# A list scheduler that lays out the engines' queues twice, with a bank limit for two products

**Profiler page.** The page is one execution under the profiler, slowest core; times in us unless marked ns, Lnnn a source line. Parts: engine busy times, 40 slices in busy tenths (PEclk is TensorE's granted clock), DMA queues, the critical chain, the costliest instruction groups (busy, mean ns, idle before and its releaser), DMA issues.

```text
span 822.5 us, 17847 instructions; the slowest of 8 cores (809.5 to 822.5 us)
## 1 busy us (share of the span) xinstructions
PE 721.5 (88%) x5888; PEld 478.8 (58%) x5888; DVE 614.6 (75%) x1555; ACT 415.5 (51%) x899; POOL 191.8 (23%) x167
## 2 busy tenths in 40 slices
PE   3779978799988887888989989889999889989996
PEld 1234466677776665676767767667767655434432
DVE  3534774688787887886888887789887789976875
ACT  1122425766574744665665647667555555422222
POOL 0000001134205612551341133034133223210100
PEclk9899988999999999999999999999999999999999
DMA  8989959754615252343635421421326859298853
GB/s 239 321 238 327 275 184 249 189 73 91 80 33 111 45 90 83 61 72 53 104 52 69 55 60 53 67 82 45 69 38 144 153 119 192 53 229 188 220 169 141
DMA packets 121486, 105.14 MB, mean 128 GB/s; under 512 B 68926, under 2 KB 102261, under 8 KB 121014
## 3 DMA queue, kind: packets, MB, share of 16 engines
q1 hardware_dynamic: 98150, 89.29, 43.1%
q0 software_dynamic: 20944, 10.53, 11.3%
q10 hardware_dynamic: 2304, 4.20, 1.5%
HBM read 79.38 MB, written 18.89 MB: 119 GB/s over the span
## 4 chain that ended last, share of the span: by engine, by line
PE 55%; DMA 15%; DVE 12%; issue 8%; ACT 5%; SPq 2%; POOL 2%; DVEq 0%; ACTq 0%; POOLq 0%
PE ps L907 13%; PE ps L953 7%; PE ps L1534 6%; PE ps L1588 5%; DMA z_k<-wmod 4%; DMA kst<-w 4%; PE ps L1306 2%; PE ps L676 2%; DMA w1t_sb<-wv 2%; DVE S L1425 2%; PE ps L1270 2%; DMA h<-xn 2%; PE ps L1396 1%; PE ps L1417 1%; PE ps L1129 1%
## 5 line engine op out<-in xcount | busy, mean ns | idle before, releaser
L907 PE MATMUL ps<-h,wq_sb 128*128 128x256 bf16 x512 | 69.7, 284 | 2.3 <-ACT wq_sb L524 2.1
L907 PE MATMUL ps<-h,wk_sb 128*128 128x256 bf16 x512 | 69.2, 279 | 0.4 <-ACT kst L966 0.4
L907 PE MATMUL ps<-h,wv_sb 128*128 128x256 bf16 x512 | 69.2, 275 | 0.1
L1588 PE MATMUL ps<-wq_sb,h 128*128 128x512 bf16 x256 | 60.7, 380 | 0.0
L1534 PE MATMUL ps<-wk_sb,ofm 128*128 128x512 bf16 x256 | 58.6, 379 | 2.1 <-DMA ofm<-o_d 2.1
L1248 POOL TENSOR_TENSOR eb<-vtm 128x1024 bf16<-128x1024 bf16 x16 | 34.1, 2128 | 111.7 <-ACT vtm L370 93.2
L1254 POOL TENSOR_SCALAR vbs<-vtm,gt 128x256 bf16<-128x256 bf16 x64 | 60.0, 949 | 0.0
L907 PEld LDWEIGHTS ps<-h,wq_sb 128*128 128x128 bf16 x512 | 50.9, 102 | 13.2 <-issue 3.9
L907 PEld LDWEIGHTS ps<-h,wk_sb 128*128 128x128 bf16 x512 | 49.4, 100 | 9.1 <-issue 1.1
L907 PEld LDWEIGHTS ps<-h,wv_sb 128*128 128x128 bf16 x512 | 49.1, 98 | 8.7 <-issue 0.5
L1093 DVE TENSOR_TENSOR E<-Qc,cb_sb 128x512 bf16<-128x512 bf16 x96 | 44.5, 463 | 10.6 <-DVE Qc L1144 0.9
(11 more groups left out here) (243 smaller groups left out, 1858.7 us busy)
## 6 DMA issues: line engine op xcount, KB each, us to landing
xs<-x SPq DMA_DIRECT2D x16, 512.0 KB, 6.8
mst<-wmod POOLq DMA_DIRECT2D x16, 512.0 KB, 7.4
xf<-x SPq DMA_DIRECT2D x16, 512.0 KB, 5.6
out<-xf SPq DMA_DIRECT2D x16, 512.0 KB, 2.7
w1t_sb<-wk SPq DMA_DIRECT2D x8, 512.0 KB, 10.2
w1t_sb<-wq SPq DMA_DIRECT2D x8, 512.0 KB, 7.1
w1t_sb<-wv SPq DMA_DIRECT2D x8, 512.0 KB, 6.7
o_d<-ob ACTq DMA_DIRECT2D x16, 256.0 KB, 2.8
```

Source lines behind the costliest of these rows:

```text
L907: (lambda e, g=g: e.matmul(bk[:, 256 * i:256 * (i + 1)], wt[:, 2048 * p + 256 * g + 128 * i:2048 * p + 256 * g + 128 * (i + 1)], hv[:, 256 ...
L1588: (lambda e, g=g: e.matmul(bk[:, :], h2[n % 3][:, 128 * g:128 * (g + 1)], wq_sb[:, 1024 * g + 512 * half:1024 * g + 512 * half + 512], sta ...
```

**Starting point.**

| what | value |
|---|---|
| time, median of 3 runs | 823.68 us (821.15 to 824.53) |
| time of the profiled execution | 824.18 us |
| its span, slowest core (core 1) | 822.5 us |
| spans of the eight cores | 809.5 to 822.5 us |
| TensorE busy | 721.5 us, 88% of the span |
| VectorE busy | 614.6 us, 75% |
| ScalarE busy | 415.5 us, 51% |
| GpSimd busy | 191.8 us, 23% |
| mean granted TensorE clock, core 1 | 0.971 of full speed |
| chain that ended last, by engine | TensorE 55%, DMA 15%, VectorE 12%, issue 8%, ScalarE 5% |

**Reference program.**

```python
sa, ca, ga, sb, cb, gb = mod            # silu(c) @ wmod, six rows; ga and gb kept away from 0
h = layernorm(x) * (1 + ca) + sa
q = silu(causal_dwconv(h @ Wq, conv_q)) # k and v in the same way; 4 heads of 256
beta = sigmoid(h @ Wb)
# delta rule over chunks: T = inv(I + tril(A, -1)), u = T @ v, w = T @ k_beta
u_i = u_i - w_i @ S;  o_i = q_i @ S + attn @ u_i;  S = S + k_i^T @ u_i
local_mix = p0 * v + p1 * fir_short(v) + p2 * fir_long(v)
o = w_global * delta_out + (1 - w_global) * local_mix
x = x + ga * (rmsnorm(o) @ Wo)
h = layernorm(x) * (1 + cb) + sb
x = x + gb * tanh(h @ W1 @ W2 @ W3 + bias)
```

**Patch.** The planner keeps, for every step, its work and the steps that it comes after (`links`). `weave` runs the whole layout once without emitting anything, by the smallest start less bonus; `tails_of` then works out, from the last step back, the longest way from each step to the end (its work, the work of those that come after it, and 120 ns for each hop; banks and places in a queue are no part of it). The layout is run again, and now `pick` takes the earliest start over all engines, then looks at the steps of the same engine that can start within 50 ns of that time (or of the time at which the engine is free, if later), and picks the one with the longest way; the bonuses play no part in the second layout. The old rule, smallest start less bonus with a filler step where the best one would leave more than 150 ns free, is gone. Output and feed-forward products get a pool of their own with three of the eight banks, in place of one with all eight.

```diff
@@ -199,9 +199,12 @@
 
     HOP = 120.0
     PIPE = 160.0
-    SLACK = 150.0
-
-    def __init__(self, queues, target, e):
+    SLACK = 50.0
+
+    def __init__(self, queues, target, e, tails=None):
+        self.tails = tails
+        self.made = {}
+        self.links = []
         self.q = queues
         self.target = target
         self.e = e
@@ -222,7 +225,19 @@
             t = max(t, step.ring.ready(step.nbanks) + self.HOP)
         return t
 
-    def put(self, step, name, start):
+    def tails_of(self):
+
+        tail = [0.0] * len(self.links)
+        out = {}
+        for i in range(len(self.links) - 1, -1, -1):
+            which, work, after = self.links[i]
+            tail[i] += work
+            out[which] = tail[i]
+            for j in after:
+                tail[j] = max(tail[j], tail[i] + self.HOP)
+        return out
+
+    def put(self, step, name, start, which):
         emits, work = step.opts[name]
         q = self.q[name]
         after = list(step.after)
@@ -247,6 +262,10 @@
             self.dma_at = max(self.dma_at, q.at) + step.land
             done = Done(step.sem, self.values[step.sem], self.dma_at + 2000.0, banks)
             inc = 16
+        here = len(self.links)
+        self.links.append((which, work + (self.PIPE if name == "tensor" else 2000.0 + step.land if step.sem else 0.0),
+                           [self.made[tok.sem, tok.value] for tok in step.after]))
+        self.made[done.sem, done.value] = here
         if name == self.target:
             for sem, value in need.items():
                 self.e.wait_ge(sem, value)
@@ -261,10 +280,9 @@
 
     def run(self, streams):
         live = []
-        for s in streams:
-            live.append([s, next(s)])
+        for i, s in enumerate(streams):
+            live.append([s, next(s), i, 0])
         while live:
-            best = None
             moved = False
             for s in live:
                 while isinstance(s[1], Need):
@@ -287,26 +305,29 @@
                     continue
                 name = min(step.opts, key=lambda n: self.start_of(step, n) + step.opts[n][1])
                 start = self.start_of(step, name)
-                ready.append((start - step.first, len(ready), s, name, start))
-            if ready:
-                best = min(ready)
-                for other in ready:
-                    if other[3] == best[3] and other[4] + other[2][1].opts[other[3]][1] < best[4] + self.SLACK:
-                        if best[4] > self.q[best[3]].at + self.SLACK:
-                            best = other
-                            break
-            if best is None:
+                ready.append((start, len(ready), s, name))
+            if not ready:
                 if moved:
                     continue
                 if not live:
                     return
                 raise RuntimeError("streams wait for each other: %r" % [s[1] for s in live][:8])
-            _, _, s, name, start = best
-            tok = self.put(s[1], name, start)
+            best = self.pick(ready)
+            start, _, s, name = best
+            tok = self.put(s[1], name, start, (s[2], s[3]))
+            s[3] += 1
             try:
                 s[1] = s[0].send(tok)
             except StopIteration:
                 live.remove(s)
+
+    def pick(self, ready):
+
+        if self.tails is None:
+            return min(ready, key=lambda r: (r[0] - r[2][1].first, r[1]))
+        first = min(ready)
+        near = [r for r in ready if r[3] == first[3] and r[0] <= max(first[0], self.q[first[3]].at) + self.SLACK]
+        return max(near, key=lambda r: (self.tails.get((r[2][2], r[2][3]), 0.0), -r[1]))
 
 
 def mmw(n):
@@ -484,12 +505,24 @@
 
         def weave(target, handle):
 
+
+            tails = None
+            for turn in range(1):
+                tails = layout(None, None, tails).tails_of()
+            prog = layout(target, handle, tails)
+            outs = [prog.board[("out", n)] for n in range(NC - NXF, NC)]
+            if target == "sync":
+                for t in outs:
+                    handle.wait_ge(t.sem, t.value)
+
+        def layout(target, handle, tails):
             queues = {n: Queue(n, s) for n, s in eng_sem.items()}
-            prog = Program(queues, target, handle)
+            prog = Program(queues, target, handle, tails)
             post = prog.post
             banks = Slots([d[:, :] for d in dn])
             ring = Share(banks, 8)
             ring_v = Share(banks, 2)
+            ring_o = Share(banks, 3)
             ring_x = Share(banks, 2)
             ring_l = Share(banks, 1)
             ring_i = Share(banks, 3)
@@ -1534,7 +1567,7 @@
                             (lambda e, g=g: e.matmul(
                                 bk[:, :], ofm[n % NOF][:, 128 * g:128 * (g + 1)],
                                 wk_sb[:, 1024 * g + 512 * half:1024 * g + 512 * half + 512], start=(g == 0), stop=(g == 7)))
-                            for g in range(8)], 8 * mmw(512), ring=ring)
+                            for g in range(8)], 8 * mmw(512), ring=ring_o)
                         post("wo_half", n, half, (mm, xt))
                     post("wo_mm", n, mm)
 
@@ -1548,7 +1581,7 @@
                         mm, xt = yield Need(("wo_half", n, half))
                         t2 = yield st("vector", [mm, xt], [lambda e, half=half, b=mm.banks[0]: e.tensor_tensor(
                             x[:, 512 * half:512 * (half + 1)], x[:, 512 * half:512 * (half + 1)], b, ALU.add)], 690)
-                        ring.give(mm.banks[0], t2)
+                        ring_o.give(mm.banks[0], t2)
                         xts.append(t2)
                         t = yield st("vector", [t2] + fr, [lambda e, half=half: e.bn_stats(
                             bs[:, 12 + 6 * half:18 + 6 * half], x[:, 512 * half:512 * (half + 1)])], 680)
@@ -1590,7 +1623,7 @@
                                 wq_sb[:, 1024 * g + 512 * half:1024 * g + 512 * half + 512], start=(g == 0), stop=False))
                             for g in range(8)] + [lambda e: e.matmul(
                                 bk[:, :], cb[0:3, CB["ones3"]:CB["ones3"] + 128], brow3[:, 512 * half:512 * (half + 1)],
-                                start=False, stop=True)], 9 * mmw(512), ring=ring)
+                                start=False, stop=True)], 9 * mmw(512), ring=ring_o)
                         post("f_half", n, half, mm)
                     post("f_mm", n, mm)
 
@@ -1627,10 +1660,7 @@
                       gates(), bfront(), vtokens(), mixing(), vscaled(),
                       spectra(), products(), longs(), conv(), proj(), prepare(), next_weights(), last_memory(), cloads(),
                       output(), ln2a(), ln2b(), ffn(), final(), residual()])
-            outs = [prog.board[("out", n)] for n in range(NC - NXF, NC)]
-            if target == "sync":
-                for t in outs:
-                    handle.wait_ge(t.sem, t.value)
+            return prog
 
         @block.tensor
         def _(e):
```

**Effect.** Faster: a run takes 3.7% less time than it did.

The kernel after the change took 793.57 us (median), against 822.85 us for the kernel before: a ratio of 0.9628, 95% interval 0.9582 to 0.9675, about 30 us less. The ratio leaves out a disturbed run that the median holds, so the two don't divide to it.

What follows compares the result with a forecast made beforehand. Behind the weight loads the prediction took TensorE as the bound, with its idle time as what can be won: 823.7 - 7 (inverse) - 4 (other idle time) + 1 (three banks), about 814 us, 8 times in 10 between 796 and 833 us.

Steps and rivals of the forecast that it cites:

- planned holes: In engine queues: the old rule places bonus steps, up to 1500 ns, ahead of work ready earlier, leaving queues idle.
- the open time: TensorE between 120 and 600 us: busy 428.5 of 480 us, so 51.5 us of idle time can be won.
- 7 + 4 us: TensorE idle time won: 7 us, half of the inverse's 14.4 us; 4 us, a tenth of the other 37 us.
- half of the inverse's waits for VectorE: Doubling steps of the inverse: TensorE's waits for VectorE, 7.8 and 6.6 us; half of 14.4 us won, 7 us.
- the last stage as long as it was: Output and feed-forward products at the end: stay as long as they are; only 6.4 us idle in the last 62.5.
- 1 us for three banks: Last stretch, output and feed-forward products: the cap at three of eight banks costs about 1 us; TensorE should seldom wait.
- The way to the other side: Recurrence and inverse served later on busy VectorE, stalling TensorE: a fifth of 51.5 us lost, near 834 us; slower side 0.29.

**Why the prediction was right on the side and wrong on the size.**

The prediction forecast about 10 us less, and about 30 us less came (822.85 to 793.57 us). It had given the faster side a chance of 0.54, hardly more than even.

**The main cause.** The old planner picked, over all engines, the step with the smallest start less a bonus of up to 1500 ns, and so kept queues standing for urgent steps that were not ready; the new one takes the earliest start over all engines, and lets priority choose only among steps of that engine that can start within 50 ns. That new rule is what gained. With it, but the old bonus in place of the longest way as the tie-break within 50 ns, the kernel took 796.48 us (ratio 0.9682, 0.9615 to 0.9749), which can't be told from the change (793.57 us, 0.9628, 0.9582 to 0.9675). With the longest way kept and holes of up to 800 ns let in, it took 907.27 us (1.1032, 1.0958 to 1.1106).

**Right in the main: planned holes cost time.** The two runs above bear that out. That the gain comes from waiting steps being passed over by ready ones, as the prediction had it, is not shown. The new rule also goes through the engines in the order of the earliest start, and no measured run separates the two. The planner's own clock, read without a chip, speaks for the order: it ends at 793.8 us with the old rule, at 796.3 us with the old rule when waiting steps are passed over on TensorE, VectorE and ScalarE, and at 758.5 us with the change. This stays open.

**Wrong: the open time was taken to be TensorE's idle time.** This is the step that failed. The prediction read 51.5 us of idle time between 120 and 600 us as all that could be won, and counted 7 + 4 us of it, less 1 us for the banks. TensorE's idle time over the whole span did fall by about that, 10.4 us (101.0 to 90.6). The other 19.2 us came out of the busy time (721.5 to 702.3 us, 5888 matmuls both times), where short stalls are hidden: every time the queue runs dry, about 0.17 us of records that are only draining count as busy. A count of matmuls in the same stretch would have shown room: 1793 in the 200 us from 400 to 600 us before, 1910 after, 1974 with the bonus as tie-break, while the busy time moved from 183.0 to 187.8 and 192.5 us.

**Wrong: half of the inverse's waits for VectorE were counted as won.** The two waits of the doubling steps on VectorE that it named fell from 14.4 to 5.3 us, but the idle time ahead of the whole inverse did not fall: 28.5 us before, 29.7 us after, now ahead of its later steps. Waits that one reads in a list can go down while the chain only waits elsewhere. So it is luck that the 10.4 us of idle time agree with the 10 us forecast: 7 us were counted on the inverse, where nothing came, and 8.2 us came ahead of the recurrence (12.6 to 4.4 us).

**Right: the last stage as long as it was.** From the first load of that stage to the end it took 156.45 us before and 156.5 us after; the stage begins 29.65 us earlier, and that is the gain.

**Too small to be told in the time: 1 us for three banks.** With that limit alone the kernel took 823.86 us (ratio 1.0017, 0.9984 to 1.0049), and the change without it 789.54 us (0.9601, 0.9513 to 0.9689); a cost of 1 us lies within these intervals. The lengths of the last stage fit it: 154.8 to 155.0 us on seven of eight cores with eight banks, 156.0 to 156.5 us with three.

**The way to the other side did not come.** It said that without bonuses the recurrence and the inverse would be served late and stall TensorE, about 834 us. TensorE's idle time ahead of the recurrence fell instead, from 12.6 to 4.4 us. The long waits that did appear (6.5 and 6.1 us ahead of single steps of the inverse) may be of this kind, but are few; VectorE was busier between 400 and 600 us (168.5 against 163.0 us), not more in the way. The longest way itself, which makes up for the bonuses, is worth little on the whole: 5.4 us less in the last stage than with bonuses, and 4.3 us more ahead of it (636.4 against 632.1 us).

**What to carry to other kernels.**

Where queues are laid out ahead of time by a model, take the earliest start over all engines, let priority choose only among steps that can start then, and don't hold an engine for an urgent step: this gained 3 to 4% here with either of two priorities, and holes of 800 ns cost 10%. Before the chip is asked, run the planner by itself and read its clock: it went from 793.8 to 758.5 us here, 35 us less, and about 30 us less were measured. Read the room on TensorE from matmuls done per stretch and from the starts of neighbouring matmuls, not from its idle time, which hid two thirds of what was won. When a named wait is removed, add up the idle time over its whole chain before counting it.

**What was not expected of the hardware.**

That the busy time of TensorE moves by 19.2 us (721.5 to 702.3 us) with the same matmuls at a slightly lower granted clock (0.971 to 0.967), because a drained queue's last records count as busy for about 0.17 us.
